# Scale factors of two layer normalisations: one phase on GpSimd, or two with two scatters between them

## The chip, the cores and the metric

The kernel runs on one core of a Trainium2 chip. Its five engines (TensorE, VectorE, ScalarE, GpSimd, SyncE) run their own instruction streams and meet only at semaphores. The metric is the device time of one launch in microseconds. GpSimd is called POOL in the profile, VectorE DVE, ScalarE ACT, TensorE PE.

## The reference

A gated cross-attention block and then a mixture-of-experts feed-forward, on 128 batches of 64 tokens with 128 features (8192 tokens):

```python
x = x + tanh(g_xattn[0]) * xattn(layernorm(x), ctx, mask, WQ, WK, WV, WO)     # 16 heads, causal mask, masked queries
x = x + tanh(g_ffn[0])   * ffn(layernorm(x), gate_w, gate_b, w1, ..., ws2, bs2)

def layernorm(x, eps=1e-05):
    return (x - mean(x)) / sqrt(var(x) + eps)

def ffn(xt, ...):
    scores = softmax(xt @ gate_w.T + gate_b)                 # 8 experts
    top_w, top_i = top_k(scores, 2)
    y = sum over the two chosen experts of weight * ((silu(xt @ w1.T + b1) * (xt @ w3.T + b3)) @ w2.T + b2)
    z = silu(xt @ ws1.T + bs1) * (xt @ ws3.T + bs3) @ ws2.T + bs2     # shared expert
    return y + z
```

Each token thus needs two layer normalisations, the one ahead of the attention and the one ahead of the experts. The first is never applied to the rows: its factor 1/sqrt(var + eps) goes into the scale of the softmax's exponential.

## The kernel before

Tokens are cut into 64 tiles of 128 rows, two tiles (UT = 2) to a unit, 32 units. The program has two parts. The first, up to about 345 us, is a software pipeline over the units: attention, residual, second normalisation, choice of the experts, and the scatter of the rows to lists by expert in HBM. The second runs the experts over those lists, scatters the results and adds them up.

In the first part every engine runs `step(n)` for n = -2 to 31. In one step it handles several units at once: f = n + 1 (first statistics), i = n (scores and softmax), u = n - 1 (probabilities times values), w = n - 2 (residual, second statistics, second normalisation), v = n - 3 (choice of experts). The order on each engine is written out by hand, and an engine works strictly in that order. What matters here:

- **VectorE**, `step` (L1080): softmax shift of unit i, which ends with a fill copy (L967); `statistics` of unit f (L948, signals `stat1`); then a wait for TensorE's projection; the logits (L1097) and the residual (L1101) of unit w; `statistics` of unit w (signals `stat2`); the choice of unit v; in some steps `place(g)`, which computes where a group's rows go; the division by the softmax's sum for unit u (L1053).
- **GpSimd**, `scale(n)` (L1218): waits for both `stat1` of unit f and `stat2` of unit w, then five small instructions on at most four columns: VE = var + eps (L1225), NG = -mean (L1227), RS = VE to the power -0.5 (L1231), NB = NG x RS (L1234), RQ = RS x mask (L1240). One semaphore, `rs_done`, tells all readers. Behind it stand a small copy (L1215) and the scatters: `send(5)` issues up to five indirect DMAs of 128 rows each (L1209) from a queue.
- **ScalarE**, `soften(i)` (L779) needs RQ of unit i for the exponential; it was computed one step earlier. `normalise(w)` (L831) is the last thing in the step and needs NB and RS of unit w; it writes the normalised rows into STAGED (L837). In the next step come two copies PT, AT, X2T, QK and two more copies PT (all L771).
- **TensorE** turns those rows in the next step (L575), then the projections, and the output projection (L609) and the logits (L614), for which VectorE waits.

The queue of the scatters is filled by group. `GROUP_UNITS = (4,) * 4 + (2,) * 3 + (1,) * 10`: groups of four, two and one units, with four scatters to a unit. A group is added in the step `placing(n)`, four steps behind its last unit: in steps 7, 11, 15 and 19 sixteen scatters each, in 21, 23 and 25 eight, from 26 on four in every step. In the last two steps (`ranks_first`, n = 30, 31) the group is placed earlier and three scatters stand ahead of `scale`.

Of the kernel before, what the change touches and what calls it, by code (L numbers as in the profile page):

```python
# [11 lines left out]
UT = 2  # L12
# [15 lines left out]
PER_STEP = 5  # L28
# [93 lines left out]
def build_program(nc, x, inputs_t, mask, attention_w, shared_w, experts, consts, dest_rows, pad_rows, out):  # L122
# [7 lines left out]
    with ctx:  # L130
# [45 lines left out]
        with ExitStack() as own:  # L176
            def sa(name, shape, dt=f32):
# [56 lines left out]
            (stat1, stat2, rs_done, qk_ready, qk_out, v_ready, v_out, s_ready, filled, sub_done, exp_done, t_ready, pt_out,  # L234
             pv_ready, norm_done, turned, at_out, x2t_out, t1_ready, op_done, lg_done, resid, xn2_done, nl_done, e_done, w_done, oh_done,
             carry_done, idx_done, stage_dest, dve_own, pool_own) = (sem(n) for n in (
                 "stat1", "stat2", "rs_done", "qk_ready", "qk_out", "v_ready", "v_out", "s_ready", "filled", "sub_done", "exp_done",
# [61 lines left out]

            def stats_taken(n):  # L300
                return count(n, -1, UNITS + 1)
# [462 lines left out]
            def _(act):  # L764
# [14 lines left out]
                def soften(i):  # L779
                    act.wait_ge(rs_done, stats_taken(i - 1))  # L780
                    for t, p in ((1, PH[:, i % 2]), (0, PL[:, i % 2, :, :, 0:HALF])):
                        act.wait_ge(sub_done, 2 * i + 2 - t)
                        nc.scalar.activation(p, p, ACT.Exp, scale=RQ[:, i % 2, t:t + 1]).then_inc(exp_done, 1)  # L783
# [47 lines left out]
                def normalise(w):  # L831
                    act.wait_ge(rs_done, stats_taken(w + 2))
# [88 lines left out]
            def _(dve):  # L921
# [141 lines left out]
                def last_residual(w):  # L1063
                    dve.wait_ge(wo_ready, w - END + 2)
                    rows = X[:, tiles_of(w), :]
                    nc.vector.scalar_tensor_tensor(
                        out=rows, in0=LAST_WO[w - END + 1][:, 0:UTOK].rearrange("p (t d) -> p t d", t=UT), scalar=TG[:, 0:1],
                        in1=rows, op0=ALU.mult, op1=ALU.add).then_inc(resid, 1)
                    wait_apart(dve, (resid, w + 1), (rs_done, stats_taken(w + 1)))
                    statistics(w, ST2, MV[:, UT:], stat2)  # L1070
# [9 lines left out]
                def step(n):  # L1080
# [7 lines left out]
                    if is_unit(f):  # L1088
                        wait_apart(dve, (x_in[f % 2], 16 * (f // 2 + 1)), *[(rs_done, stats_taken(n - 1))] * (f >= 1))
# [104 lines left out]
            def _(pool):  # L1194
# [23 lines left out]
                def scale(n):  # L1218
                    f, w = n + 1, n - 2
                    if is_unit(f):  # L1220
                        pool.wait_ge(stat1, f + 1)
                    if is_unit(w):
                        pool.wait_ge(stat2, w + 1)
                    own = slice(0 if is_unit(f) else UT, 2 * UT if is_unit(w) else UT)
                    own_p.done(nc.gpsimd.tensor_tensor(VE[:, own], MV[:, own, 1], EPSV[:, own], ALU.add))  # L1225
                    if is_unit(w):
                        own_p.done(nc.gpsimd.tensor_scalar(NG[:, :], MV[:, UT:, 0], -1.0, None, ALU.mult))  # L1227
                        if w >= 1:
                            pool.wait_ge(xn2_done, w)
# [3 lines left out]
                    if is_unit(w):  # L1233
                        ins = nc.gpsimd.tensor_tensor(NB[:, :], NG[:, :], RS[:, UT:], ALU.mult)  # L1234
                    if is_unit(f):
                        if is_unit(w):
                            own_p.done(ins)
                        if f >= 2:
                            pool.wait_ge(exp_done, 2 * f - 2)
                        ins = nc.gpsimd.tensor_tensor(RQ[:, f % 2, :], RS[:, 0:UT], NM[:, tiles_of(f)], ALU.mult)  # L1240
                    ins.then_inc(rs_done, 1)
                    if is_unit(w - 1):
# [12 lines left out]
                def step(n):  # L1255
                    if ranks_first(n):
                        add_group(placing(n))
                        send(3)
                    if is_unit(n + 1) or is_unit(n - 2):
                        scale(n)  # L1260
                    if placing(n) and not ranks_first(n):
                        add_group(placing(n))
                    send(PER_STEP)
# [4 lines left out]
                scale(UNITS)  # L1268
                add_group(LAST[1])
                send(4)  # L1270
                scale(UNITS + 1)
# [106 lines left out]
```

## Time and profile before

| | us |
|---|---|
| runs | 1131.45, 580.6, 582.87 (median 582.87) |
| profiled execution, its own time | 579.29 |
| its span, first to last instruction | 577.5 |
| PE busy | 480.2 (83%) |
| DVE busy | 418.2 (72%) |
| ACT busy | 328.0 (57%) |
| POOL busy | 330.2 (57%) |
| POOL: 128 scatters of rows (L1209) | 126.9 busy, 991 ns each |
| POOL: 35 powers (L1231) | 34.8 busy |
| the same, four columns x29, two columns x6 | 1050 ns, 716 ns each |

The median of three is the higher of the two executions that agree; the third took about twice as long. The shares are means over both parts, which have different limits. The scatters of the second part (L1287) are others, behind the loop.

### The profile page before, as it was taken

The page shows a single profiled execution, that of the slowest core. Times are in us where ns is not written, and L with a number is a line of the kernel's source. Part 1 is how long each engine was busy: PE and PEld are TensorE (multiplying, and loading weights), DVE is VectorE, ACT ScalarE, POOL GpSimd, SP SyncE. Part 2 cuts the span into 40 slices and gives each one's busy share as a digit, 9 for nine tenths or more (in the row PEclk, how much of TensorE's full clock was granted, in tenths as well). Part 3 has the DMA queues.
Part 4 walks back from the last instruction along what each step waited for, and adds up shares of the span by engine and source line. Part 5 has one row for each costly group of instructions (what it writes and reads, how often), then busy time and mean ns, then how long its engine had stood idle before and what let it go on. Part 6 is the DMA issues. An engine that isn't in the chain of part 4 may idle for free. (4 is left out here: it accounts for less than half of the span.)

```text
span 577.5 us, 22000 instructions
## 1 busy us (share of the span) xinstructions
PE 480.2 (83%) x8759; PEld 408.8 (71%) x8759; DVE 418.2 (72%) x1293; ACT 328.0 (57%) x780; POOL 330.2 (57%) x480
## 2 busy tenths in 40 slices
PE   5798989889998999889866788999999999999000
PEld 3577777778777777777755567999999999998000
DVE  3778788888887888889985464766666766667275
ACT  2676777768677776768644324555555555555000
POOL 2112137567476477767776723777777777677300
PEclk9989999999998999999988699999999999999655
DMA  4412223424234343433121489566666666611598
GB/s 155 141 43 74 85 73 96 127 78 144 81 94 131 88 116 105 119 100 106 60 67 39 142 226 317 186 204 215 215 200 211 195 211 218 198 65 54 175 391 331
DMA packets 61302, 84.84 MB, mean 147 GB/s; under 512 B 11120, under 2 KB 36848, under 8 KB 61040
## 3 DMA queue, kind: packets, MB, share of 16 engines
q1 hardware_dynamic: 48992, 58.92, 33.6%
q0 software_dynamic: 8704, 17.97, 8.8%
q10 hardware_dynamic: 3504, 6.54, 3.2%
q8 instruction: 70, 1.15, 0.8%
q14 instruction: 32, 0.26, 0.2%
HBM read 52.85 MB, written 24.28 MB: 134 GB/s over the span
## 5 line engine op out<-in xcount | busy, mean ns | idle before, releaser
L1287 POOL DMA_INDIRECT expert_results<-YW,XB x144 | 138.3, 961 | 65.2 <-issue 34.5
L1209 POOL DMA_INDIRECT routed_rows<-STAGED,IDX x128 | 126.9, 991 | 39.3 <-issue 36.1
L771 ACT ACTIVATE PT<-BANKS 128x512 f32<-128x512 f32 x128 | 70.8, 615 | 6.1 <-PE BANKS L485 5.4
L485 PE MATMUL BANKS<-CST,LATE 128*128 128x128 f32 x512 | 70.4, 281 | 0.7 <-ACT PT L771 0.5
L905 ACT ACTIVATE YW<-YB,XB 128x128 f32<-128x128 f32 x144 | 46.0, 390 | 36.7 <-DVE YB L1172 32.1
L485 PEld LDWEIGHTS BANKS<-CST,LATE 128*128 128x128 f32 x512 | 59.0, 144 | 10.8 <-issue 7.8
L495 PE MATMUL BANKS<-VX,PT 128*32 128x18 f32 x4096 | 55.6, 188 | 10.3 <-issue 9.7
L771 ACT ACTIVATE VX<-BANKS 64x128 f32<-64x128 f32 x128 | 35.1, 275 | 48.2 <-PE BANKS L522 44.2
L1225 POOL TENSOR_TENSOR VE<-MV,EPSV 128x4 f32<-128x4 f32 (+1 forms) x35 | 6.9, 197 | 96.5 <-DVE MV L954 96.3
L495 PEld LDWEIGHTS BANKS<-VX,PT 128*32 128x32 f32 x4096 | 46.6, 111 | 18.9 <-issue 16.8
L897 ACT ACTIVATE SG<-BANKS,LATE 128x256 f32<-128x256 f32 x72 | 34.1, 473 | 43.8 <-PE BANKS L729 43.6
L783 ACT ACTIVATE LATE<-LATE,RQ 128x1024 f32<-128x1024 f32 x64 | 57.5, 971 | 0.0
L1134 DVE SCALAR_TENSOR_TENSOR HS<-BANKS,SW,SGS 128x256 f32<-128x256 f32 x64 | 28.0, 479 | 39.8 <-ACT SGS L879 39.8
L959 DVE TENSOR_REDUCE MX<-BANKS 128x16 f32<-128x1024 f32 x32 | 39.0, 1219 | 21.3 <-PE BANKS L470 21.3
L1165 DVE SCALAR_TENSOR_TENSOR HT<-BANKS,LATE,SG 128x256 f32<-128x256 f32 x72 | 34.8, 483 | 24.7 <-ACT SG L897 24.1
L837 ACT ACTIVATE STAGED<-X,NB,RS 128x128 f32<-128x128 f32 x64 | 28.1, 486 | 35.5 <-POOL RQ L1240 28.3
L470 PE MATMUL BANKS<-LATE,QK 32*32 32x128 f32 (+1 forms) x2048 | 45.5, 344 | 2.6 <-issue 2.6
L728 PE MATMUL BANKS<-XCT,LATE 128*128 128x256 f32 x144 | 43.9, 387 | 4.0 <-DVE XCT L1176 3.1
L729 PE MATMUL BANKS<-XCT,LATE 128*128 128x256 f32 x144 | 42.8, 379 | 0.0
L961 DVE TENSOR_TENSOR LATE<-BANKS,MX 128x1024 f32<-128x1024 f32 x32 | 39.2, 1224 | 1.1
L737 PEld LDWEIGHTS BANKS<-LATE,HT 128*128 128x128 f32 x288 | 37.7, 192 | 1.8
L470 PEld LDWEIGHTS BANKS<-LATE,QK 32*32 32x32 f32 x2048 | 27.1, 105 | 16.0 <-issue 5.9
(128 smaller groups left out, 1031.3 us busy)
## 6 DMA issues: line engine op xcount, KB each, us to landing
LATE<-in_experts SPq DMA_DIRECT2D x72, 257.0 KB, 3.1
XB<-routed_rows SPq DMA_DIRECT2D x72, 130.0 KB, 3.1
XCT<-in_inputs_t SPq DMA_DIRECT2D x32, 256.0 KB, 2.9
STAGED<-expert_results SPq DMA_DIRECT2D x28, 256.0 KB, 6.1
X<-in_x SPq DMA_DIRECT2D x32, 128.0 KB
out<-X ACTq DMA_DIRECT2D x16, 256.0 KB, 5.5
LATE<-QK SPq DMA_DIRECT2D x126, 32.0 KB
expert_results<-YW,XB POOLq DMA_INDIRECT x144
```

The costliest lines, as they stand in the source:

```text
L470: last = nc.tensor.matmul(SCORES[cols, g, t, :, k0:], QK[rows, i % 2, t * TILE + 32 * b:t * TILE + 32 * b + 32], KB[rows, i % 2, :, SEQ * ...
L485: last = nc.tensor.transpose(T[half][:, o:o + 128], cols, ident)
L495: last = nc.tensor.matmul(M0[q, c:c + VW], PT[:, 2 * (1 - t) + hp // 4, o:o + 32], VX[:, u % VBUFS, b // 2, b % 2, hp, :], start=True, sto ...
L728: nc.tensor.matmul(H[p][:, 0:ETILE], WB[:, j % SLOTS, p, 0:128], cols, start=True, stop=True)
L729: nc.tensor.matmul(H[p][:, ETILE:2 * ETILE], WB[:, j % SLOTS, p, 128:256], cols, start=True, stop=True).then_inc(h_ready, 1)
L771: return nc.scalar.activation(dst, src, ACT.Copy)
L783: nc.scalar.activation(p, p, ACT.Exp, scale=RQ[:, i % 2, t:t + 1]).then_inc(exp_done, 1)
L905: nc.scalar.activation(YW[:, (j - 1) % 2, p, a, :], YB[:, p, a, :], ACT.Copy, scale=XB[:, (j - 1) % SLOTS, p, a, DIM:DIM + 1]).then_inc(yw ...
L959: own_v.done(nc.vector.tensor_reduce(out=MX[:, 1], in_=SCORES[:, :, 1], axis=AX.X, op=ALU.max))
L961: nc.vector.tensor_tensor(PH[:, i % 2].rearrange("p g (h k) -> p g h k", h=HG), SCORES[:, :, 1], spread(MX[:, 1], 3, SEQ), ALU.subtract).t ...
L1209: nc.gpsimd.indirect_dma_start(routed[:, :], bass.IndirectOffsetOnAxis(ap=IDX[:, s, g.slots.start + t:g.slots.start + t + 1], axis=0), STA ...
L1287: nc.gpsimd.indirect_dma_start(results[:, :], bass.IndirectOffsetOnAxis(ap=XB[:, b, p, a, DIM + 1:DIM + 2].bitcast(i32), axis=0), YW[:, b ...
```

## The change

GpSimd's `scale` is cut in two. `scale_q(f)` waits for `stat1` alone and computes VE, RS and RQ of unit f on two columns, with a semaphore `rq_done` of its own. `scale_rows(w)` waits for `stat2` alone and computes VE, NG, RS and NB of unit w, with `nb_done`. Between them stand two scatters, behind them three, in place of five behind both. In the last two steps of the loop three scatters stood ahead of `scale`; they now stand between the two phases. The readers' waits follow: ScalarE's `soften` and VectorE's first statistics wait for `rq_done`, ScalarE's `normalise` for `nb_done`.

```diff
-PER_STEP = 5
+BETWEEN, BEHIND = 2, 3
...
                 def soften(i):
-                    act.wait_ge(rs_done, stats_taken(i - 1))
+                    act.wait_ge(rq_done, i + 1)
...
                 def normalise(w):
-                    act.wait_ge(rs_done, stats_taken(w + 2))
+                    act.wait_ge(nb_done, w + 1)
...
-                    wait_apart(dve, (resid, w + 1), (rs_done, stats_taken(w + 1)))
+                    wait_apart(dve, (resid, w + 1), (nb_done, w))
...
-                        wait_apart(dve, (x_in[f % 2], 16 * (f // 2 + 1)), *[(rs_done, stats_taken(n - 1))] * (f >= 1))
+                        wait_apart(dve, (x_in[f % 2], 16 * (f // 2 + 1)), *[(rq_done, f)] * (f >= 1))
...
@@ -1215,31 +1213,33 @@
                     nc.gpsimd.tensor_copy(STAGE[:, :, ring_of(v).start:ring_of(v).stop, DIM + 1].bitcast(i32),
                                           DEST[:, :, tiles_of(v)]).then_inc(stage_dest, 1)
 
-                def scale(n):
-                    f, w = n + 1, n - 2
-                    if is_unit(f):
-                        pool.wait_ge(stat1, f + 1)
-                    if is_unit(w):
-                        pool.wait_ge(stat2, w + 1)
-                    own = slice(0 if is_unit(f) else UT, 2 * UT if is_unit(w) else UT)
+                def root(own):
                     own_p.done(nc.gpsimd.tensor_tensor(VE[:, own], MV[:, own, 1], EPSV[:, own], ALU.add))
-                    if is_unit(w):
-                        own_p.done(nc.gpsimd.tensor_scalar(NG[:, :], MV[:, UT:, 0], -1.0, None, ALU.mult))
-                        if w >= 1:
-                            pool.wait_ge(xn2_done, w)
+
+                def power(own):
                     own_p.wait()
                     own_p.done(nc.gpsimd.tensor_tensor(RS[:, own], VE[:, own], HALFNEG[:, own], ALU.pow))
                     own_p.wait()
-                    if is_unit(w):
-                        ins = nc.gpsimd.tensor_tensor(NB[:, :], NG[:, :], RS[:, UT:], ALU.mult)
-                    if is_unit(f):
-                        if is_unit(w):
-                            own_p.done(ins)
-                        if f >= 2:
-                            pool.wait_ge(exp_done, 2 * f - 2)
-                        ins = nc.gpsimd.tensor_tensor(RQ[:, f % 2, :], RS[:, 0:UT], NM[:, tiles_of(f)], ALU.mult)
-                    ins.then_inc(rs_done, 1)
-                    if is_unit(w - 1):
+
+                def scale_q(f):
+
+                    pool.wait_ge(stat1, f + 1)
+                    root(slice(0, UT))
+                    power(slice(0, UT))
+                    if f >= 2:
+                        pool.wait_ge(exp_done, 2 * f - 2)
+                    nc.gpsimd.tensor_tensor(RQ[:, f % 2, :], RS[:, 0:UT], NM[:, tiles_of(f)], ALU.mult).then_inc(rq_done, 1)
+
+                def scale_rows(w):
+
+                    pool.wait_ge(stat2, w + 1)
+                    root(slice(UT, 2 * UT))
+                    own_p.done(nc.gpsimd.tensor_scalar(NG[:, :], MV[:, UT:, 0], -1.0, None, ALU.mult))
+                    if w >= 1:
+                        pool.wait_ge(xn2_done, w)
+                    power(slice(UT, 2 * UT))
+                    nc.gpsimd.tensor_tensor(NB[:, :], NG[:, :], RS[:, UT:], ALU.mult).then_inc(nb_done, 1)
+                    if w >= 1:
                         set_places(w - 1)
 
                 def add_group(g):
@@ -1253,22 +1253,26 @@
                         scatter(o, s, t)
 
                 def step(n):
+                    if is_unit(n + 1):
+                        scale_q(n + 1)
                     if ranks_first(n):
                         add_group(placing(n))
                         send(3)
-                    if is_unit(n + 1) or is_unit(n - 2):
-                        scale(n)
+                    else:
+                        send(BETWEEN)
+                    if is_unit(n - 2):
+                        scale_rows(n - 2)
                     if placing(n) and not ranks_first(n):
                         add_group(placing(n))
-                    send(PER_STEP)
+                    send(BEHIND)
 
                 run(step)
                 add_group(LAST[0])
                 send(2)
-                scale(UNITS)
+                scale_rows(END - 1)
                 add_group(LAST[1])
                 send(4)
-                scale(UNITS + 1)
+                scale_rows(END)
                 send(2)
                 pool.wait_ge(xn2_done, UNITS)
                 set_places(END)
```

GpSimd's instructions in steps 8 and 9 of the loop, with the semaphores that they wait for. Before:

```order
L1225 TENSOR_TENSOR VE<-MV,EPSV 128x4 [waits stat2,stat1]
L1227 TENSOR_SCALAR NG<-MV 128x2
L1231 TENSOR_TENSOR RS<-VE,HALFNEG 128x4 [waits pool_own,xn2_done]
L1234 TENSOR_TENSOR NB<-NG,RS 128x2 [waits pool_own]
L1240 TENSOR_TENSOR RQ<-RS,NM 128x2 [waits exp_done]
L1215 COPY STAGED<-DEST 128x2x2
L1209 DMA routed_rows<-STAGED,IDX 69632x130 x5
```

The same place in the changed kernel, one step (L1217, L1221 and so on are its own line numbers):

```order
L1217 TENSOR_TENSOR VE<-MV,EPSV 128x2 [waits stat1]
L1221 TENSOR_TENSOR RS<-VE,HALFNEG 128x2 [waits pool_own]
L1231 TENSOR_TENSOR RQ<-RS,NM 128x2 [waits exp_done,pool_own]
L1207 DMA routed_rows<-STAGED,IDX 69632x130 x2
L1217 TENSOR_TENSOR VE<-MV,EPSV 128x2 [waits stat2]
L1237 TENSOR_SCALAR NG<-MV 128x2
L1221 TENSOR_TENSOR RS<-VE,HALFNEG 128x2 [waits pool_own,xn2_done]
L1241 TENSOR_TENSOR NB<-NG,RS 128x2 [waits pool_own]
L1213 COPY STAGED<-DEST 128x2x2
L1207 DMA routed_rows<-STAGED,IDX 69632x130 x3
```

One VE and one RS on four columns have become two of each on two columns, and two of the five scatters have moved from behind NB to ahead of the second VE. In the first step of a group (7, 11, 15, 19) the queue is empty at BETWEEN, and the step has three scatters, all behind. Counted by the code, 19 steps have two scatters between the phases: 8 to 10, 12 to 14, 16 to 18 and 20 to 29.

## Rows read from the trace of the kernel before

**Rows 1.** Waits between 60 and 320 us: waiter, releaser, total us, times, longest.

```profile
POOL VE L1225 <- DVE MV L954: 52.9, 25, 8.0
ACT VX L771 <- PE BANKS L522: 38.0, 25, 2.7
...
ACT STAGED L837 <- POOL RQ L1240: 26.2, 22, 7.1
```

**Rows 2.** VectorE in order of time, one step: start, us, instruction, idle before it.

```profile
169.71 0.25 DVE L954 BATCH_NORM_AGGREGATE MV<-ST 128x2 f32<-128x6 f32 x2
170.82 0.17 DVE L1097 TENSOR_TENSOR LM<-BANKS,AW 128x16 f32<-128x16 f32 x1 [0.87 <-PE BANKS L614]
...
172.08 0.25 DVE L954 BATCH_NORM_AGGREGATE MV<-ST 128x2 f32<-128x6 f32 x2
```

**Rows 3.** GpSimd in order of time, the same step.

```profile
163.63 0.19 POOL L1225 TENSOR_TENSOR VE<-MV,EPSV 128x4 f32<-128x4 f32 x1 [0.17 <-DVE MV L954]
...
165.43 0.20 POOL L1240 TENSOR_TENSOR RQ<-RS,NM 128x2 f32<-128x2 f32 x1
165.57 0.19 POOL L1215 COPY STAGED<-DEST 128x4 int32<-128x4 int32 x1
...
171.12 0.96 POOL L1209 DMA_INDIRECT routed_rows<-STAGED,IDX  x1 [0.30 <-issue]
172.48 0.19 POOL L1225 TENSOR_TENSOR VE<-MV,EPSV 128x4 f32<-128x4 f32 x1 [0.41 <-DVE MV L954]
```

**Rows 4.** ScalarE in order of time, the same step.

```profile
165.66 0.88 ACT L837 ACTIVATE STAGED<-X,NB,RS 128x128 f32<-128x128 f32 x2 [0.92 <-POOL RQ L1240]
...
168.54 1.13 ACT L771 ACTIVATE PT<-BANKS 128x512 f32<-128x512 f32 x2
```

**Rows 5.** TensorE in order of time, the same step.

```profile
169.73 0.71 PE L609 MATMUL BANKS<-AW,AT 128*128 128x128 f32 x4 [0.16 <-ACT PT L771]
```

**Rows 6.** GpSimd's VE and one VectorE row, 45 to 109 us, in order of time.

```profile
45.02 0.20 POOL L1225 TENSOR_TENSOR VE<-MV,EPSV 128x4 f32<-128x4 f32 x1 [6.85 <-DVE MV L954]
...
81.25 0.20 POOL L1225 TENSOR_TENSOR VE<-MV,EPSV 128x4 f32<-128x4 f32 x1 [7.33 <-DVE MV L954]
...
88.43 0.25 DVE L954 BATCH_NORM_AGGREGATE MV<-ST 128x2 f32<-128x6 f32 x2
...
90.55 0.20 POOL L1225 TENSOR_TENSOR VE<-MV,EPSV 128x4 f32<-128x4 f32 x1 [0.31 <-DVE MV L954]
...
99.40 0.19 POOL L1225 TENSOR_TENSOR VE<-MV,EPSV 128x4 f32<-128x4 f32 x1 [0.41 <-DVE MV L954]
...
108.25 0.19 POOL L1225 TENSOR_TENSOR VE<-MV,EPSV 128x4 f32<-128x4 f32 x1 [0.41 <-DVE MV L954]
```

**Rows 7.** GpSimd in order of time, where only two columns are computed.

```profile
9.27 0.19 POOL L1225 TENSOR_TENSOR VE<-MV,EPSV 128x2 f32<-128x2 f32 x1 [6.38 <-DVE MV L954]
...
10.34 0.19 POOL L1240 TENSOR_TENSOR RQ<-RS,NM 128x2 f32<-128x2 f32 x1
...
307.39 0.19 POOL L1225 TENSOR_TENSOR VE<-MV,EPSV 128x2 f32<-128x2 f32 x1 [0.99 <-DVE MV L954]
...
308.73 0.20 POOL L1234 TENSOR_TENSOR NB<-NG,RS 128x2 f32<-128x2 f32 x1
```

**Rows 8.** TensorE pauses in order of time, steps 10 and 18.

```profile
108.55 0.51 PE L495 MATMUL BANKS<-VX,PT 128*32 128x18 f32 x38 [1.64 <-issue]
...
181.75 0.38 PE L495 MATMUL BANKS<-VX,PT 128*32 128x18 f32 x22 [1.62 <-issue]
```

**Rows 9.** GpSimd's VE of steps 19 and 29.

```profile
192.75 0.19 POOL L1225 TENSOR_TENSOR VE<-MV,EPSV 128x4 f32<-128x4 f32 x1 [7.97 <-DVE MV L954]
...
285.00 0.20 POOL L1225 TENSOR_TENSOR VE<-MV,EPSV 128x4 f32<-128x4 f32 x1 [0.58 <-DVE MV L954]
```

**Rows 10.** VectorE's fill copy and the scatter that starts behind it.

```profile
281.90 0.42 DVE L967 COPY LATE<-MASKED 128x512 f32<-128x512 f32 x1
282.06 1.09 POOL L1209 DMA_INDIRECT routed_rows<-STAGED,IDX  x1 [0.30 <-issue]
```

More of the change, by code:

```diff
@@ L233, in build_program @@
             stage_in = [sem(f"stage_in{r}") for r in range(RING)]
-            (stat1, stat2, rs_done, qk_ready, qk_out, v_ready, v_out, s_ready, filled, sub_done, exp_done, t_ready, pt_out,
+            (stat1, stat2, rq_done, nb_done, qk_ready, qk_out, v_ready, v_out, s_ready, filled, sub_done, exp_done, t_ready, pt_out,
              pv_ready, norm_done, turned, at_out, x2t_out, t1_ready, op_done, lg_done, resid, xn2_done, nl_done, e_done, w_done, oh_done,
              carry_done, idx_done, stage_dest, dve_own, pool_own) = (sem(n) for n in (
-                 "stat1", "stat2", "rs_done", "qk_ready", "qk_out", "v_ready", "v_out", "s_ready", "filled", "sub_done", "exp_done",
+                 "stat1", "stat2", "rq_done", "nb_done", "qk_ready", "qk_out", "v_ready", "v_out", "s_ready", "filled", "sub_done", "exp_done",
                  "t_ready", "pt_out", "pv_ready", "norm_done", "turned", "at_out", "x2t_out", "t1_ready", "op_done", "lg_done", "resid",
@@ L298, in t1_uses @@
                 return count(n, 2, UNITS - 1)
-            def stats_taken(n):
-                return count(n, -1, UNITS + 1)
             def tiles_of(u):
```

## The prediction

> **What bounds the kernel now.** I read the views in this order: the table of waits, then one step of the middle of the program on each engine in order of time, then the same loop where GpSimd has no scatters. The first 320 us are a loop over 32 units (step n does part of units n-3 to n+2); everything after it is untouched by the diff, so the question is the length of a step.
>
> The waits between 60 and 320 us [rows 1] show that ScalarE's normalisation (L837) waited 26.2 us for GpSimd's scale factors in 22 of its steps, and ScalarE's value copies waited 38.0 us for TensorE. GpSimd in turn waited 52.9 us for VectorE's statistics. So the four engines stand in a ring, and I follow it through one step. Rows' starts, in us:
>
> - VectorE ends the second statistics at 172.08 + 0.25 = 172.33 [rows 2]; one step earlier they ended at 163.48, and GpSimd began at 163.63, 0.15 later [rows 3].
> - GpSimd's factors take from 163.63 to the end of RQ at 165.43 + 0.20 = 165.63, so 2.00 us [rows 3]. ScalarE's normalisation starts at 165.66 [rows 4].
> - ScalarE works in order down to its last PT copy, which ends at 168.54 + 1.13 = 169.67 [rows 4]. TensorE's projection waited for it, 169.73 [rows 5]. VectorE takes the result at 170.82 and ends the second statistics at 172.33 [rows 2]. GpSimd starts the next factors at 172.48 [rows 3].
>
> That closes: 172.48 - 163.63 = **8.85 us**, with no idle stretch on it that another engine would explain. From the start of ScalarE's normalisation to the next VE is 172.48 - 165.66 = 6.82 us; the rest, 2.03 us, is GpSimd. The 36 us between 45.02 and 81.25 hold four steps without any scatter and are no shorter, 9.06 us each [rows 6], so the scatters cost nothing today. The five of a step run from 165.76 (end of the small copy) to 171.12 + 0.96 = 172.08, 6.32 us or **1.26 each** [rows 3], and end just before the second statistics arrive. They are hidden by 0.4 us.
>
> **The change, part by part.** GpSimd now waits for the *first* statistics, computes RQ, issues two scatters, then waits for the second statistics.
>
> *Shorter latency.* The steps with two columns only show both new pieces: VE start to RQ end is 10.34 + 0.19 - 9.27 = 1.26 us, VE start to NB end is 308.73 + 0.20 - 307.39 = 1.54 us [rows 7]. The ring now contains 1.54 in place of 2.00: **-0.46 us** a step wherever GpSimd is free in time. An on-time step becomes 8.85 - 0.46 = 8.39.
>
> *More work.* RQ and NB used to share one VE and one power; together the two phases take 1.26 + 1.54 = 2.80 us in place of 2.00. GpSimd's own round in a step of five scatters is 1.26 + 2 x 1.26 + 1.54 + 0.14 (small copy) + 3 x 1.26 + about 0.02 = **9.26 us**. Before it was 2.14 + 6.32 = 8.46, under the 8.85. GpSimd thus becomes a bound by itself.
>
> *The two scatters between.* Behind the wait for the first statistics now stand RQ, two scatters and the whole second phase, for which ScalarE waits. The first statistics end at 169.71 + 0.25 = 169.96, the second at 172.33 [rows 2]: 2.37 us apart, and 1.50 where VectorE doesn't have the wait of 0.87 that stands there. What is put there takes 0.15 + 1.26 + 2.52 = 3.93 us. So the second phase starts up to 1.6 to 2.4 us late. How late, follows from when the first statistics come. They hang on the softmax, thus on the step before: 169.96 - 163.63 = 6.33 us after VE in a plain step [rows 2, 3], and 88.43 + 0.25 - 81.25 = 7.43 after VE in a step in which VectorE places a group of four units [rows 6]. If VE itself was late by l, the statistics were not, so the interval to the next VE is
>
> x = the larger of 9.26 and a + 3.93 - l, with a = 6.33 or 7.43, and l = the last x less its on-time value.
>
> *Steps 3 to 7*, no scatters between: 5 x -0.46 = **-2.3** (0 if TensorE's values, the 38.0 us of [rows 1], take over at once; that is the other end).
>
> *Steps 8 to 19*, three groups of sixteen scatters. Two stand between in three steps of four (before: 9.30, 8.85, 8.85 [rows 6]). Step 8: 7.43 + 3.93 = 11.36, late by 11.36 - (9.30 - 0.46) = 2.52. Step 9: 10.26 - 2.52 is under 9.26, so 9.26, late by 0.87. Step 10: 10.26 - 0.87 = 9.39. That is 30.01 against 27.00. The fourth step has none between, -0.46. Each group: +2.55, in all +7.7. In two of the fourth steps TensorE has a pause of 1.6 us that is not GpSimd's [rows 8]; there the lateness of 1.0 hides in it, 0.54 each beyond the 0.46: together **+6.6**.
>
> *Steps 20 to 29*, smaller groups, two between in every step. The trace has 285.00 - 192.75 = 92.25 us for these ten [rows 9]. Placing is shorter, so a lies between 6.33 and 7.43; I take 7.1, nearer to the placing step since VectorE still places there. 11.36 once, then 9.26 and 7.1 + 3.93 - 0.56 = 10.47 in turn (0.56 = 9.26 less 8.7, an on-time step that places): 11.36 + 5 x 9.26 + 4 x 10.47 = 99.5, so **+7.3**. With a = 6.33 throughout it is 9.3 a step, +3; with 7.43, +9.
>
> *Steps 30, 31 and the tail.* Step 30 had 3 scatters ahead of the factors already; 22.39 us for two steps [rows 7, 9]. The five scatters of step 29 shrink to three (-2.5), RQ and a later start of that round give it back. I take **0**, between -2.3 and +1.5.
>
> *Scatters beside VectorE's copy.* A scatter that starts 0.16 us behind VectorE's fill copy of 0.42 us takes 1.09 in place of 0.96, +0.13 [rows 10]. The third scatter behind now falls near that copy; 19 steps of it would be 2.5, I take half, **+1.2**. The Trainium skill (SBUF — State Buffer, "Who interferes with whom") says that GpSimd and such a VectorE copy exclude each other and the later one blocks fully until the first ends. The trace agrees that something is lost, with 0.13 us; by full blocking for all of the 0.42 the same 19 steps would be 8.
>
> *New semaphores* cost nothing: ScalarE's softmax step, which RQ is for, is not among those that wait in [rows 1], and the two waits are covered by the same instructions as before.
>
> Sum: -2.3 + 6.6 + 7.3 + 0 + 1.2 = **+12.8 us**. The profiled execution took 579.29 us, so 592.1; on the median of the runs shown, 582.87, it is 595.7. The three undisturbed executions (579.29, 580.6, 582.87) have a mean of 580.9; I predict **594 us**, in between.
>
> **Rivals.**
>
> 1. *The bound is only GpSimd's own round.* If the lateness after a placing step is absorbed by slack I have not seen (TensorE's and ScalarE's waits, 38.0 us in [rows 1], speak for some), each of the 19 steps with two scatters between costs 9.26 - 8.85 = 0.41, so 7.8; less 2.3, less 3 x 0.46 for the fourth steps, plus 1.2 it is +5, 586. Against it: the ring of [rows 2 to 5] has no slack on its GpSimd piece.
> 2. *The scatters between find cover, and the latency counts.* This is the other side: then all 29 steps from step 3 on get -0.46, which is -13, 569 or, bounded by the next ring (ScalarE's values, TensorE), about 573. It decides at the gap from first to second statistics: 3.8 us are needed, 1.5 to 2.4 are there in [rows 2]. A later TensorE would widen it, but only after the step has already grown.
> 3. *Blocking at full length* beside VectorE's copies, the mechanism of [rows 10] with the whole 0.42: +8 in place of +1.2, 601. By that page of the Trainium skill it would be so; the row's 0.13 speaks against it.
> 4. *Lateness that does not shrink*: if the first statistics always come 7.43 behind VE and the last steps get no relief, steps 20 to 31 cost 11 and not 7, and one more us falls to each earlier group: +20, 602.
> 5. *Nothing happens*, since the softmax gets its factors earlier and nobody needs them earlier: that would hold if the second phase kept its place, and it does not.
>
> **How the numbers follow.** Chances: forecast 0.57, rival 1 0.21, rival 2 0.05, rival 3 0.06, rival 4 0.10, rival 5 0.01. A difference under 2%, 11.7 us here, is what a measurement of this kernel can't tell from no change. The forecast's +12.8 lies just above it: three quarters of its share count as slower (0.42), with rivals 3 and 4 it is 0.58; within 2% are the rest, 0.38; faster 0.04. The range reaches from just under rival 1 to just over rival 4: 584 to 603, which leaves out rival 2 and the outer ends of the others.
>
> **What would show it.** In the new profile, the intervals of VE in the second phase should read 8.4 without scatters between, about 11.4 right behind a group of four, then 9.3 and 9.4. ScalarE's wait for NB should grow from 26.2 us in 22 waits to over 45. GpSimd's VE of the second phase should start with no idle time before it in 19 steps (it ends a scatter, it does not wait). Everything behind the loop should keep its length. Wrong would be: idle time on GpSimd before the second phase in the steps with scatters between (rival 2), or steps of 9.26 right behind a placing step (rival 1).

## The result, and the profile after

The changed kernel takes **596.28 us** (median of 9 runs, 592.0 to 600.91), the kernel before 581.41 us on the same chips (10 runs). The ratio is 1.0247, 95% interval [1.0215, 1.0279]: slower by about 14 us. One execution of the changed kernel (600.91 us) fell in a slower state, and the ratio is that of the fast ones alone. The forecast was 594, inside a range of 584 to 603. The profiled execution took 597.28 us with a span of 595.5, 18.0 more than the span before.

The page of the changed kernel, first its table of engines and the row of TensorE's granted clock (40 slices of the span, in tenths):

```profile
span 595.5 us, 22058 instructions
PE 486.5 (82%) x8759; PEld 414.7 (70%) x8759; DVE 418.2 (70%) x1293; ACT 329.1 (55%) x780; POOL 350.2 (59%) x538
...
PEclk9899998998979998989997569999999999999655
...
L1207 POOL DMA_INDIRECT routed_rows<-STAGED,IDX x128 | 128.2, 1002 | 38.6 <-issue 34.3
...
L1221 POOL TENSOR_TENSOR RS<-VE,HALFNEG 128x2 f32<-128x2 f32 x64 | 46.0, 718 | 7.2
```

VectorE and ScalarE are as busy as before; GpSimd has 20 us more, 11 of them for the powers (64 on two columns, 46.0 us, in place of 29 on four and 6 on two, 34.8 us). What stretched the program is in the waits between 60 and 335 us (waiter, releaser, total us, times, longest):

```profile
ACT STAGED L835 <- POOL NB L1241: 48.6, 25, 7.0
POOL VE L1217 <- DVE MV L952: 45.2, 26, 5.1
ACT VX L769 <- PE BANKS L520: 33.7, 24, 2.9
...
PE BANKS L573 <- ACT STAGED L835: 22.9, 13, 3.4
...
DVE LM L1095 <- PE BANKS L612: 19.2, 9, 5.4
```

ScalarE's wait for its scale factors went from 26.2 [rows 1], with 5.7 us more that the same view puts down to NB, to 48.6 us, and TensorE now waits 22.9 us for the rows that ScalarE normalises (5.3 before). GpSimd waits *less* than before (45.2 against 52.9 us): it is late, not idle.

GpSimd in order of time, step 7 (no scatter between) into step 8 (the first with two between) and step 9; it answers to [rows 3]:

```profile
78.43 0.20 POOL L1217 TENSOR_TENSOR VE<-MV,EPSV 128x2 f32<-128x2 f32 x1 [0.88 <-DVE MV L952]
...
79.74 0.20 POOL L1241 TENSOR_TENSOR NB<-NG,RS 128x2 f32<-128x2 f32 x1
...
81.26 1.23 POOL L1207 DMA_INDIRECT routed_rows<-STAGED,IDX  x1 [1.20 <-issue]
...
86.07 0.19 POOL L1217 TENSOR_TENSOR VE<-MV,EPSV 128x2 f32<-128x2 f32 x1 [1.05 <-DVE MV L952]
...
87.14 0.20 POOL L1231 TENSOR_TENSOR RQ<-RS,NM 128x2 f32<-128x2 f32 x1
87.50 1.03 POOL L1207 DMA_INDIRECT routed_rows<-STAGED,IDX  x1 [0.16 <-issue]
88.84 0.96 POOL L1207 DMA_INDIRECT routed_rows<-STAGED,IDX  x1 [0.30 <-issue]
89.83 0.20 POOL L1217 TENSOR_TENSOR VE<-MV,EPSV 128x2 f32<-128x2 f32 x1
...
99.51 0.19 POOL L1217 TENSOR_TENSOR VE<-MV,EPSV 128x2 f32<-128x2 f32 x1 [0.41 <-DVE MV L952]
```

VectorE, the two statistics of that step 8:

```profile
85.73 0.25 DVE L952 BATCH_NORM_AGGREGATE MV<-ST 128x2 f32<-128x6 f32 x2
...
87.12 0.25 DVE L952 BATCH_NORM_AGGREGATE MV<-ST 128x2 f32<-128x6 f32 x2
```

The second statistics are ready at 87.12 + 0.25 = 87.37, but GpSimd starts on them at 89.83, 2.46 us late: it is busy with RQ and two scatters. Step 8, counted from the rows' VE of step 7 to its own, lasts 89.83 - 78.43 = 11.40 us. Step 9 (89.83 to 99.51) lasts 9.68.

The intervals between the starts of the rows' VE, in us, with *again*, a second profile of the changed kernel:

| step | before | forecast | after | again |
|---|---|---|---|---|
| 8, 9, 10 | 9.30, 8.85, 8.85 | 11.36, 9.26, 9.39 | 11.40, 9.68, 10.34 | 11.35, 9.66, 10.25 |
| 12, 13, 14 | 8.85, 8.89, 8.85 | the same | 11.09, 9.43, 10.24 | 11.09, 9.75, 10.37 |
| 16, 17, 18 | 8.85, 8.85, 8.85 | the same | 11.10, 10.86, 9.94 | 11.10, 9.45, 10.24 |
| 21, 23, 25 | 9.26, 9.66, 10.19 | 9.26 | 9.25, 10.73, 9.25 | 9.25, 9.26, 9.26 |
| 22, 24, 26 | 8.84, 8.85, 9.15 | 10.47 | 10.34, 10.86, 11.54 | 10.35, 10.36, 10.74 |
| **3 to 7** | 44.99 | -2.3 | -1.97 | -2.0 |
| **8 to 19** | 111.50 | +6.6 | +9.60 | +9.9 |
| **20 to 29** | 92.25 | +7.3 | +10.51 | +7.7 |
| **30, 31** | 22.39 | 0 | -0.36 | -0.34 |

Behind the loop (from the last unit's VE to the end) it is 255.7 us before and 256.6 after. So nearly all of the loss arises in steps 8 to 29, where two scatters stand between the two phases in 19 of 22 steps. Which part of it is due to where they stand, and which to the split itself, the experiments show.

### The profile page after: what moved, and what is told of

Read it like the earlier page. It is cut to its first block and busy times, and to the rows that moved or that the text cites. A ratio compares the mean times of both kernels' runs of the same rounds, so it can differ in the third digit from the quotient of the medians.

```text
span 595.5 us, 22058 instructions
## 1 busy us (share of the span) xinstructions
PE 486.5 (82%) x8759; PEld 414.7 (70%) x8759; DVE 418.2 (70%) x1293; ACT 329.1 (55%) x780; POOL 350.2 (59%) x538
## 3 DMA queue, kind: packets, MB, share of 16 engines
q10 hardware_dynamic: 3504, 6.54, 3.1%
## 5 line engine op out<-in xcount | busy, mean ns | idle before, releaser
L1207 POOL DMA_INDIRECT routed_rows<-STAGED,IDX x128 | 128.2, 1002 | 38.6 <-issue 34.3
L483 PE MATMUL BANKS<-CST,LATE 128*128 128x128 f32 x512 | 72.7, 288 | 0.6 <-ACT PT L769 0.6
L483 PEld LDWEIGHTS BANKS<-CST,LATE 128*128 128x128 f32 x512 | 61.2, 148 | 11.0 <-issue 8.0
L1217 POOL TENSOR_TENSOR VE<-MV,EPSV 128x2 f32<-128x2 f32 x64 | 12.8, 199 | 90.0 <-DVE MV L952 89.3
L1163 DVE SCALAR_TENSOR_TENSOR HT<-BANKS,LATE,SG 128x256 f32<-128x256 f32 x72 | 34.8, 484 | 25.0 <-ACT SG L895 24.5
L957 DVE TENSOR_REDUCE MX<-BANKS 128x16 f32<-128x1024 f32 x32 | 39.0, 1220 | 16.3 <-PE BANKS L468 16.2
L1221 POOL TENSOR_TENSOR RS<-VE,HALFNEG 128x2 f32<-128x2 f32 x64 | 46.0, 718 | 7.2
```

Of the source, the lines that this page charges most:

```text
L483: last = nc.tensor.transpose(T[half][:, o:o + 128], cols, ident)
L1207: nc.gpsimd.indirect_dma_start(routed[:, :], bass.IndirectOffsetOnAxis(ap=IDX[:, s, g.slots.start + t:g.slots.start + t + 1], axis=0), STA ...
L1221: own_p.done(nc.gpsimd.tensor_tensor(RS[:, own], VE[:, own], HALFNEG[:, own], ALU.pow))
```

## The experiments

Each ratio is to the kernel before, run on the same chip. The forecast's theory (where the expectations use letters, it is A) is that the **place** matters: two scatters behind the wait for the first statistics make the second phase late, and the ring of the four engines turns later. Its first rival (B) is that the **amount** matters, GpSimd's longer own round with two phases and the separate semaphores. A theory that came with the result (C) is that TensorE's lower **clock** adds to it.

**again**: the changed kernel once more, no edit.

> The changed kernel once more, as the yardstick for the three others on the same chip. All theories: 596 us, 1.025 times the kernel before.

Measured: 596.52 us, 1.0272 [1.0217, 1.0327]; span 593.8. The excess over the forecast in steps 8 to 19 is there again (+9.9), that in steps 20 to 29 is not (+7.7 in place of +10.5). The first is the kernel's, the second mostly that execution's.

**ahead**: the kernel before, one phase, but two of the five scatters ahead of both waits.

```diff
                         send(3)
+                    else:
+                        send(2)
                     if is_unit(n + 1) or is_unit(n - 2):
                         scale(n)
...
-                    send(PER_STEP)
+                    send(3)
```

> The kernel before, one phase and one semaphore, with two scatters ahead of it and three behind in place of five behind. The scatters ahead wait for nothing and follow the last step's. Theory A (a scatter costs only where it stands behind the wait for the first statistics and ahead of the rows): the round on GpSimd is the same, 581 to 583 us. Rival (any scatter ahead of the factors delays them): 590 or more.

Measured: 581.67 us, 1.0006 [0.9979, 1.0033]. GpSimd of that kernel in order of time, a scatter that stands ahead of the phase, and the phase:

```profile
162.43 0.96 POOL L1209 DMA_INDIRECT routed_rows<-STAGED,IDX  x1 [0.30 <-issue]
163.54 0.19 POOL L1225 TENSOR_TENSOR VE<-MV,EPSV 128x4 f32<-128x4 f32 x1 [0.15 <-DVE MV L954]
```

The same two scatters, moved to the other side of the step but ahead of *both* waits, are done before the statistics come, and cost nothing. Moving them is harmless; putting them behind the first wait is not.

**b0, b1, b3**: the changed kernel with none, one and three scatters between, always five to a step.

```diff
-BETWEEN, BEHIND = 2, 3
+BETWEEN, BEHIND = 0, 5        # b0;  1, 4 in b1;  3, 2 in b3
```

> The changed kernel with no scatter between the phases and five behind: the split into two phases and the two semaphores alone. Theory A (the place of the two scatters is the cost): GpSimd's own round of 9.26 us bounds the steps with five scatters, 0.4 more than the 8.85 of before, in some twelve of them; the steps without scatters and the first of a group gain 0.46. Sum -2 to +2: 580 to 583 us. Theory B (the 0.8 us more work on GpSimd is the cost, wherever the scatters stand): 596.

> The changed kernel with one scatter between the phases and four behind. Theory A (what stands between the first and the second statistics delays the rows): between stand 0.15 + 1.26 + 1.26 = 2.67 us in place of 3.93. A step behind a placing step 7.43 + 2.67 = 10.1 in place of 11.36, the others 9.26, GpSimd's own round. The sum is then -2.3 + 2.5 + 1.2, +1 to +4: 583 to 586 us. Theory B (the cost is the 0.8 us more work on GpSimd, wherever the scatters stand): 596.

> The changed kernel with three scatters between the phases and two behind. Theory A: 0.15 + 1.26 + 3.78 = 5.19 us stand between. A step behind a placing step 12.6, then 9.26, then 10.65; in steps 20 to 29 9.26 and 11.7 in turn. The sum is +28 against the kernel before: 609 us, with the lower clock behind long waits up to 614. Theory B: 596.

Measured, with the interval of step 8:

| between | us | ratio | step 8 |
|---|---|---|---|
| 0 | 586.76 | 1.0108 [1.0078, 1.0138] | 10.32 |
| 1 | 589.02 | 1.0131 [1.0096, 1.0166] | 10.34 |
| 2 (*after*) | 596.28 | 1.0247 [1.0215, 1.0279] | 11.40 |
| 3 | 621.94 | 1.0656 [1.0602, 1.0711] | 12.38 |

The order is as expected, and it is steep, although every row has the same instructions. But b0 and b1 are 3 to 4 us above the upper end of what was expected, b3 8 us. What was missed in the first two shows in b0's GpSimd, step 7 into step 9:

```profile
79.24 0.20 POOL L1217 TENSOR_TENSOR VE<-MV,EPSV 128x2 f32<-128x2 f32 x1 [0.87 <-DVE MV L952]
...
80.55 0.20 POOL L1241 TENSOR_TENSOR NB<-NG,RS 128x2 f32<-128x2 f32 x1
...
82.03 1.23 POOL L1207 DMA_INDIRECT routed_rows<-STAGED,IDX  x1 [1.12 <-issue]
...
87.35 0.96 POOL L1207 DMA_INDIRECT routed_rows<-STAGED,IDX  x1 [0.30 <-issue]
88.33 0.20 POOL L1217 TENSOR_TENSOR VE<-MV,EPSV 128x2 f32<-128x2 f32 x1
...
89.56 0.20 POOL L1217 TENSOR_TENSOR VE<-MV,EPSV 128x2 f32<-128x2 f32 x1
...
98.78 0.20 POOL L1217 TENSOR_TENSOR VE<-MV,EPSV 128x2 f32<-128x2 f32 x1
```

The two phases and five scatters take 98.78 - 89.56 = 9.22 us with no idle time before either phase: this is GpSimd's own round, forecast at 9.26. But the step in which a group is placed takes 1.1 us more. The group's first scatter stands ready at about 80.9 and starts at 82.03: the factors now come earlier, and VectorE's `place`, which computes the list's places, doesn't. Its last write ends at 81.00 here, at 80.23 in *after* and at 82.94 in the kernel before, and in all three the first scatter starts 1.03 us behind it. In *after* the same gap (1.20 us at 81.26) is there and costs nothing, as GpSimd then waits for the first statistics anyway (1.05 us at 86.07). In b0 and b1 the round is the bound, and the gap adds to it. Not all of b0's profile is the split's: its steps 11 and 19 last 12.40 and 12.29 us (10.42 and 11.42 before), and TensorE pauses for 2.2 us in each for no wait that the trace shows (1.6 before). By the runs, even without any scatter between, the split costs about 1%, an interval clear of no change: the amount matters too, and by the middle values with less than half of the whole.

In b3 the wait of TensorE for the rows is 34.2 us in 11 waits, its mean clock in the loop 0.91, and steps 9 to 11 last 9.88, 12.08 and 10.97 where 9.26 and 10.65 were expected of the first two. The clock is low in two of them (0.83, 1.00 and 0.69); how much of the 8 us it explains isn't shown.

**fill**: in five steps, each the second behind a placing step, TensorE repeats one of its small turns eight more times ahead of its wait for the rows, so that it isn't idle there. What the kernel computes stays the same.

```diff
+FILLED = (9, 13, 17, 21, 25)
...
-                        for t in range(UT):
+                        for t in [t for _ in range(9 if n in FILLED else 1) for t in range(UT)]:
```

> The changed kernel, with TensorE repeating the turn of A eight more times (about 1.8 us of matmuls) in steps 9, 13, 17, 21 and 25, just where it otherwise sits idle for ScalarE's late rows (2.59, 2.13, 2.55, 2.46 and 2.46 us in the trace). Theory C (the idle time also costs TensorE its granted clock, 0.82, 0.82 and 0.69 of full in steps 9, 13 and 17, and the slow matmuls lengthen the ring): the clock stays at 1.00 in these steps, steps 9 and 10 shrink from 9.68 and 10.34 towards 9.3 and 9.4, about 1.3 us for each of three or four patches, so 592 us. Rival (the clock is a mark of the lateness and costs nothing): 596, or up to 2 us more where the filling is longer than the wait.

What it is to undo is seen in *after*, TensorE in order of time, steps 9 and 10:

```profile
92.34 0.44 PE L573 MATMUL BANKS<-CST,STAGED 128*128 128x128 f32 x2 [2.59 <-ACT STAGED L835]
...
93.09 1.06 PE L583 MATMUL BANKS<-XCT,AW 128*128 128x256 f32 x2
...
102.84 0.59 PE L583 MATMUL BANKS<-XCT,AW 128*128 128x256 f32 x2
```

and in the windows of *after* (stretch, its length, busy us of PE, PEld, DVE, ACT and POOL, granted clock, DMA share, GB/s):

```profile
89.83:99.51 9.68, 7.03 (x154) 6.03 (x154) 4.84 (x16) 5.96 (x11) 7.61 (x13) 0.82 0.16 51
...
92.30:96.50 4.20, 4.16 (x72) 3.44 (x76) 1.02 (x6) 3.44 (x8) 3.41 (x6) 0.59 0.18 57
102.00:106.00 4.00, 3.85 (x90) 3.43 (x87) 3.83 (x9) 4.00 (x9) 2.34 (x3) 1.00 0.71 217
```

Behind the wait of 2.59 us the granted clock is 0.59 over the next 4 us, near the lower level (0.5, or 1.2 GHz), and L583 takes 1.06 in place of 0.59 us. Ten us later, behind no wait, it is 1.00. The kernel before has 1.00 in every step from 3 to 30 but one.

Measured: 592.26 us, 1.016 [1.0097, 1.0223]. The same steps in *fill*:

```profile
89.44:98.72 9.28, 8.12 (x210) 6.83 (x209) 5.71 (x22) 6.37 (x14) 7.59 (x14) 1.00 0.17 54
98.72:108.11 9.39, 8.56 (x238) 7.01 (x232) 7.29 (x26) 6.66 (x16) 7.71 (x14) 1.00 0.53 151
```

With more work on TensorE the two steps are *shorter*, 9.28 and 9.39 for 9.68 and 10.34, at a granted clock of 1.00, and they are what the recurrence gave (9.26, 9.39). TensorE's wait for the rows fell from 22.9 us to 12.5. The other two filled steps, 21 and 25, had nothing to undo: they last 9.25 us in *after* as well, at clocks of 1.00 and 0.95. And something of the gain is lost elsewhere: step 15 of *fill* takes 11.65 us at a clock of 0.73, where *after* has 8.94.

**fill2**: the same in steps 9, 13 and 17, and twelve repeats in step 31.

```diff
-FILLED = (9, 13, 17, 21, 25)
+FILLED = {9: 9, 13: 9, 17: 9, 31: 13}
```

> The changed kernel, with TensorE repeating the turn of A eight more times in steps 9, 13 and 17 and twelve more times in step 31, where the trace has waits of 2.0 to 2.6 us and of 3.4 us. Theory C (lower granted clock behind the waits lengthens the ring): steps 9 and 10, 13 and 14, 17 and 18 read 9.3 and 9.4 to 9.6 in place of 9.7 and 10.3, 1.2 us for each pair, and step 32 some tenths less: 591 to 592 us, 1.018 times the kernel before. Rival (the clock costs nothing): 596, 1.026.

Measured: 596.8 us, 1.025 [1.0193, 1.0308]; expected were 591 to 592 if the clock is the cause of the excess. The windows of steps 9 and 10 in *fill2*:

```profile
93.39:102.69 9.30, 8.23 (x214) 6.87 (x216) 5.74 (x22) 6.42 (x14) 7.61 (x14) 1.00 0.17 53
102.69:112.03 9.34, 8.49 (x232) 6.99 (x232) 7.23 (x26) 6.51 (x16) 7.66 (x13) 1.00 0.51 151
```

In place the effect is back: the three pairs 9+10, 13+14, 17+18 take 56.5 us in place of 59.7 in *again*. But the total doesn't show it. In this profile step 4 takes 10.44 us (8.49 in *again*), step 15 10.09 and step 30 13.37, at clocks of 0.83 to 0.90 where before had 1.00, and a pause of TensorE that no wait explains lies in or just ahead of each. The one ahead of step 15 is in *fill* too, at the same instruction; first *fill*, then *fill2*:

```profile
147.02 0.59 PE L521 MATMUL BANKS<-AW,XCT 128*128 128x128 f32 x2 [1.60 <-issue]
...
150.92 0.38 PE L521 MATMUL BANKS<-AW,XCT 128*128 128x128 f32 x2 [1.61 <-issue]
```

None of the other eleven traces has a pause of this size there. So this one goes with the repeats, though not why; for steps 4 and 30 nothing ties them to the repeats. What TensorE's clock costs in these three pairs is thus settled, some 3 us; what it costs in the whole is not: *fill* is below *again* on the same chip (592.26 and 596.52), *fill2* on another chip has the ratio of the changed kernel, and the intervals of the two overlap.

**nbsem**: the kernel before, one phase, with a semaphore of its own for NB, signalled ahead of RQ. It takes the one useful piece of the change alone.

```diff
                     if is_unit(w):
-                        ins = nc.gpsimd.tensor_tensor(NB[:, :], NG[:, :], RS[:, UT:], ALU.mult)
+                        nc.gpsimd.tensor_tensor(NB[:, :], NG[:, :], RS[:, UT:], ALU.mult).then_inc(nb_done, 1)
...
-                    act.wait_ge(rs_done, stats_taken(w + 2))
+                    act.wait_ge(nb_done, w + 1)
...
```

> The kernel before, one phase as it was, but NB signals with a semaphore of its own ahead of RQ: the second half of the change's idea with none of its added work. The rows come 0.15 us earlier (NB ends at 165.48, RQ at 165.63). If GpSimd's piece is on the ring in nearly every step: 29 x 0.15 = -4 us, 577. If other rings (ScalarE's values, TensorE) take over: 581.

Measured: 579.88 us, 0.997 [0.9933, 1.0008]. Two starts of VE in *nbsem*:

```profile
138.34 0.19 POOL L1225 TENSOR_TENSOR VE<-MV,EPSV 128x4 f32<-128x4 f32 x1 [0.27 <-DVE MV L954]
...
147.04 0.20 POOL L1225 TENSOR_TENSOR VE<-MV,EPSV 128x4 f32<-128x4 f32 x1 [0.26 <-DVE MV L954]
```

The plain step is 8.70 in place of 8.85, the 0.15 of RQ, as expected; the total can't be told from no change. A separate semaphore costs nothing that these runs can see.

**percol**: *nbsem*, NB by one instruction per column straight from the mean, without NG.

```diff
-                        own_p.done(nc.gpsimd.tensor_scalar(NG[:, :], MV[:, UT:, 0], -1.0, None, ALU.mult))
...
-                        nc.gpsimd.tensor_tensor(NB[:, :], NG[:, :], RS[:, UT:], ALU.mult).then_inc(nb_done, 1)
+                        for t in range(UT):
+                            ins = nc.gpsimd.tensor_scalar(NB[:, t:t + 1], MV[:, UT + t, 0:1], RS[:, UT + t:UT + t + 1], -1.0, ALU.mult, ALU.mult)
+                        ins.then_inc(nb_done, 1)
```

> The kernel before, one phase, NB signalled ahead of RQ, and NB computed in one instruction for each of its two columns (mean x RS x -1) in place of NG ahead of the power and one product behind it. VE start to NB end is estimated at 0.27 + 1.04 + 0.08 + 0.34 = 1.73 us, against 2.00 to the end of RQ before; GpSimd's work stays the same. If its piece is on the ring in every step and no other ring takes over: up to -0.27 x 29 = -8 us, 573 to 577. If the steps from 20 on are bound by VectorE's placing: -4, 577. If the ring had slack: 581.

Measured: 581.82 us, 0.9983 [0.9947, 1.002], where 573 to 577 was expected. A miss; 581 was named only for a ring with slack, which is not what happened. The kernel's page has the reason:

```profile
L1234 POOL TENSOR_SCALAR NB<-MV,RS 128x1 f32<-128x1 f32 x64 | 16.1, 266 | 3.2
```

One such instruction takes 266 ns on a single column, where `tensor_tensor` on two takes about 200. VE start to NB end became 1.99 us, against 140.19 - 138.34 = 1.85 in *nbsem*.

**rowsfirst**: the two phases of the change, the rows' first, no scatter between; four scatters a step up to step 18, five from 19 on.

```diff
                 def step(n):
-                    if is_unit(n + 1):
-                        scale_q(n + 1)
...
-                    else:
-                        send(BETWEEN)
                     if is_unit(n - 2):
                         scale_rows(n - 2)
+                    if is_unit(n + 1):
+                        scale_q(n + 1)
...
-                    send(BEHIND)
+                    send(5 if n >= FULL_FROM else 4)      # FULL_FROM = 19
```

> The changed kernel with the second phase (rows) first and the first phase (softmax factors) behind it, then the scatters, four a step up to step 18 and five from step 19. The rows no longer wait for scatters or for RQ, 1.54 us in place of 2.00 on the ring. Up to step 18 GpSimd's round is 8.0 us, under the ring's 8.39; from 19 on it is 9.26. Theory A: steps 3 to 18 gain up to 0.46 each, -5 to -7, the rest is level: 574 to 577 us. If the gain of the shorter latency is taken by another ring: 581.

Measured: 576.59 us, **0.9922 [0.9891, 0.9954]**, as expected. One step of its GpSimd:

```profile
94.35 0.19 POOL L1217 TENSOR_TENSOR VE<-MV,EPSV 128x2 f32<-128x2 f32 x1 [0.42 <-DVE MV L952]
...
95.67 0.20 POOL L1241 TENSOR_TENSOR NB<-NG,RS 128x2 f32<-128x2 f32 x1
...
97.01 0.20 POOL L1231 TENSOR_TENSOR RQ<-RS,NM 128x2 f32<-128x2 f32 x1
...
101.44 0.96 POOL L1207 DMA_INDIRECT routed_rows<-STAGED,IDX  x1 [0.30 <-issue]
102.81 0.19 POOL L1217 TENSOR_TENSOR VE<-MV,EPSV 128x2 f32<-128x2 f32 x1 [0.41 <-DVE MV L952]
```

The step is 102.81 - 94.35 = 8.46 us, the 8.39 of the forecast's on-time step: the same two phases and the same shorter latency, with everything that isn't urgent behind them, and GpSimd is on time (0.41 us idle). With five scatters (steps 21, 22) it is 9.21, GpSimd's own round, as in b0. So in these steps the order alone gives nothing over b0; up to step 18 order and number of scatters changed together, and their shares weren't told apart.

**mixed**: *rowsfirst* up to step 18, and from 19 on, where five scatters a step are needed, one phase on four columns with NB signalled ahead of RQ.

```diff
+                def both(n):
...
+                    root(slice(0, 2 * UT))
...
+                    power(slice(0, 2 * UT))
+                    nc.gpsimd.tensor_tensor(NB[:, :], NG[:, :], RS[:, UT:], ALU.mult).then_inc(nb_done, 1)
...
+                    if n >= FULL_FROM and is_unit(n + 1):
+                        both(n)
+                    else:
```

> Up to step 18 as in the kernel with the rows' phase first (two phases, 1.54 us to the rows, four scatters), from step 19 on one phase for both on four columns with NB signalled ahead of RQ (1.85 us to the rows, five scatters). GpSimd's own round in the steps from 19 on falls from 9.26 to about 8.5 us, so they are bound by the ring again, about 0.15 under the kernel before. Theory A: steps 20 to 29 take 92 us or less in place of the 94 of the kernel with the rows' phase first: 574 us against its 576.6, 0.988 times the kernel before. If GpSimd's round is not what binds these steps: no difference from it, 576 to 577.

Measured: 574.74 us, **0.9882 [0.9828, 0.9936]**, as expected, the best version here. Step 22 of it is 8.70 us. By the runs it can't be told from *rowsfirst*, whose interval overlaps; both beat the kernel before by about 1%, with intervals clear of no change.

## Why the prediction was right, and where it was off

**The ring, and steps right behind a placing step.** Right. Forecast 11.36, measured 11.40, 11.09 and 11.10. From the end of the first statistics to the rows' VE it was 3.85, 3.83 and 3.84 us, forecast at 3.93; the statistics came 7.55, 7.26 and 7.26 us behind VE, forecast at 7.43. Rival 1 (only the own round, 9.26 here) falls with it. The table of b0 to b3 shows the dependence on what stands between.

**Shorter latency, -0.46.** Right where GpSimd is on time: steps 3 to 7 gave -1.97 for -2.3, and *rowsfirst* runs at 8.46.

**GpSimd's own round, 9.26.** Right: 9.25 and 9.26 in steps 21 and 25, 9.22 in b0.

**Lateness that shrinks.** Right. Behind a late VE the first statistics came early, 3.60 us after VE in step 9 and 4.07 in step 21, and step 21 is back at 9.25. Rival 4 denied this relief and falls, although its costs (some +10 for steps 8 to 19, +11 for 20 to 31) are close to what *after* alone shows; *again* has +7.7 for the later ones.

**Steps 8 to 19, +6.6.** This term was mis-sized: +9.6 and +9.9. By the table, the pairs behind the first step (9.26 + 9.39 forecast, three times, 55.95) took 60.49 in *after* and 59.72 in *again*, +4.5 and +3.8. *fill* and *fill2* show at steps 9 and 10 that the recurrence itself was right and what it left out: TensorE, which had to wait 2.6 us, came back at the lower clock, and the ring's stretch on TensorE, taken at its old length, was longer. I had taken durations from rows at full clock and never asked what the new wait would do to them. Another +0.9 was a wrong base: I took 27.0 us for each group's three steps before, and the second and third had 26.6. The first steps of groups two and three (11.1, not 11.36: -0.5) and the fourth steps (-1.9 in *after*, -0.8 in *again*) give part of it back.

**Steps 20 to 29, +7.3.** In *again* +7.7: 9.25, 10.35, 9.26, 10.36, 9.26 in steps 21 to 25, where 9.26 and 10.47 in turn were forecast. The assumed 7.1 less 0.56, 6.54, was measured as 6.51 and 6.54 in steps 22 and 24 of *again*; that 7.1 had been a choice between 6.33 and 7.43, so some luck is in it. In *after* it was +10.5, with steps 23, 24 and 26 longer by 1.5, 0.5 and 0.8; that is not the change's, as *again* lacks it.

**Scatters beside VectorE's copy, +1.2.** Not found on the path. The steps at GpSimd's own round read 9.25 to 9.26, with nothing added, but in steps 21 and 25 a scatter meets only the last 0.08 us of a copy, so they don't test it. In all 128 scatters there is 1.4 us more busy time (1002 against 991 ns each); the first scatter of each pair between, 1.03 in place of 0.96 us in 19 steps, accounts for it. Rival 3, the copy's full length, has two rows of step 9 of *after* against it, the scatter and the copy that starts in its middle:

```profile
91.67 1.13 POOL L1207 DMA_INDIRECT routed_rows<-STAGED,IDX  x1 [0.17 <-issue]
92.27 0.42 DVE L965 COPY LATE<-MASKED 128x512 f32<-128x512 f32 x1
```

Both run at once, 92.27 to 92.69, and the copy takes its usual 0.42 us. The Trainium skill (SBUF — State Buffer, "Who interferes with whom") says that the one of the two that starts later blocks until the first ends, which would have held the copy until 92.80. The trace doesn't agree here: the measured loss is 0.04 us on the scatter (1.13, where the first scatter behind the small copy takes 1.09 elsewhere). The longest copy beside a scatter in *after* takes 0.68 us, 0.26 more, and the one scatter of steps 8 to 29 that meets 0.2 us of a copy from behind, in step 13, takes 1.03.

**A term not seen**: the wait of a group's first scatter for its placing (1.1 to 1.2 us). [Rows 6] had the placing in them, but I counted it for the statistics alone. It was harmless here and is in what b0 and b1 took beyond their expectation.

**Steps 30, 31 and the tail, 0.** -0.36 and -0.34, and behind the loop +0.9 and, in *again*, +1.5: right in size.

**The other rivals.** Rival 2 (cover for the scatters): the gap between the two statistics was 1.4 us in step 8 where 3.8 were needed, and in 16 of the 19 steps GpSimd had no idle time before the second phase. The forecast said all 19; the exceptions are steps 9 (0.41), 17 (1.62) and 23 (1.50), in which TensorE's clock was low (0.82, 0.69, 0.84) and the second statistics came late. In *again* they are steps 9, 13 and 17, and with TensorE's wait filled none of these has idle time there. Rival 5 falls with the result. ScalarE's wait, forecast at over 45 us, is 48.6, and 46.5 in *again*.

**The sum.** +12.8 forecast, +14.9 between the medians, +18.0 and +16.3 between single spans. The term of steps 8 to 19 was 3.0 and 3.3 us too small, and the 1.2 for the copies, which wasn't found, covered a part of that: the total came out closer than its terms. Of what is missing the lower clock in three pairs of steps is the largest piece that the runs show (3.3 us between *again* and *fill2*, with the other terms of steps 8 to 19 partly against it); the remainder lies within what single executions differ by, and I leave it open.

## What to carry to other kernels

When a helper engine serves a ring, order its work so that what the ring waits for stands right behind its own wait, and all that can be late, transfers' issue above all, behind that. A wait for an *early* event is not a free place: everything put behind it must fit in the gap to the next event, and that gap is read from the trace. Splitting one phase into two also pays each fixed cost twice (2.80 us in place of 2.00 here), which sets a bound of its own; and a new wait on TensorE can change how fast it works afterwards.

## What the runs showed of the hardware

- **TensorE's granted clock can fall behind a wait of 2.0 to 2.6 us.** In step 9 of *after* it was 0.59 over the 4 us that follow, and matmuls took nearly twice their duration (L583 1.06 for 0.59 us); with the wait filled by repeated turns it stayed at 1.00, and the two steps were 1.35 us shorter although TensorE had more to do. The length of the wait doesn't settle it: behind 2.01 us in step 13 of *again* the next 4 us have 0.57, behind 2.44 us in its step 21 they have 1.00, as behind 2.46 us in steps 21 and 25 of *after*. What differs isn't shown. TensorE of *again*, and the window of the whole step 21:

```profile
213.73 0.44 PE L573 MATMUL BANKS<-CST,STAGED 128*128 128x128 f32 x2 [2.44 <-ACT STAGED L835]
...
211.21:220.46 9.25, 6.48 (x198) 5.50 (x198) 5.90 (x23) 6.37 (x15) 7.58 (x14) 1.00 0.21 65
```

- **TensorE pauses that no wait explains** are in every kernel, and many come back at the same step. Before has them at 108.55 (1.64 us) and 181.75 (1.62) [rows 8]. Nine of the thirteen traces have one of 1.2 to 2.3 us in step 10 or 11, between 106.5 and 108.9 us, and eleven have one of 1.0 to 2.2 us in step 18 or 19. The two that have neither are *fill* and *fill2*, whose TensorE has more instructions: theirs are in steps 14 (1.60 and 1.61 us) and 20 (1.38 both). That speaks for a tie to the place in TensorE's program; the cause is open. Others, such as that of 256.2 us in *ahead*, are in single traces. Behind some of them too the clock is low. TensorE of *ahead*, in order of time:

```profile
256.20 0.46 PE L495 MATMUL BANKS<-VX,PT 128*32 128x18 f32 x18 [1.25 <-issue]
...
259.96 1.97 PE L485 MATMUL BANKS<-CST,LATE 128*128 128x128 f32 x8
...
263.61 1.04 PE L485 MATMUL BANKS<-CST,LATE 128*128 128x128 f32 x8
```

The same eight matmuls take 1.97 and, 3.7 us later, 1.04. Such a pause moves a step by 1 to 3 us, so one profile can't price a change of 1 us per step in a stretch that has one; *again* corrected one reading here, and *fill2* another.
